# Graph layer on one Trainium2 core: pair-weight copy in another order, router logits formed the other way round, first edge scores ahead of the value products

**Trace summary.** The page is one execution under the profiler, slowest core; times in us unless marked ns, Lnnn a source line. Parts: engine busy times, 40 slices in busy tenths (PEclk is TensorE's granted clock), DMA queues, the critical chain, the costliest instruction groups (busy, mean ns, idle before and its releaser), DMA issues.

```text
span 1142.0 us, 15877 instructions
## 1 busy us (share of the span) xinstructions
PE 1016.0 (89%) x5993; PEld 757.4 (66%) x5993; DVE 681.2 (60%) x1282; ACT 562.8 (49%) x915; POOL 278.9 (24%) x237
## 2 busy tenths in 40 slices
PE   2989978799999998799999778789999988999894
PEld 2966557788887655698889556569887643444341
DVE  7766767776674676745344688766445462344244
ACT  2467535432345763463323799936440112666571
POOL 6103000144544454454420243300000050000004
PEclk9999999899999999999999899999999789999997
DMA  8986201132233211223329254121420955669925
GB/s 248 260 223 224 101 1 38 38 76 75 51 92 76 39 2 2 39 49 84 88 65 233 69 150 115 46 70 44 146 72 3 407 150 181 217 198 359 375 92 163
DMA packets 97482, 141.68 MB, mean 124 GB/s; under 512 B 47379, under 2 KB 47501, under 8 KB 96783
## 3 DMA queue, kind: packets, MB, share of 16 engines
q1 hardware_dynamic: 38798, 84.03, 21.4%
q0 software_dynamic: 49568, 40.52, 16.0%
q10 hardware_dynamic: 9042, 16.13, 4.4%
HBM read 111.57 MB, written 28.88 MB: 123 GB/s over the span
## 4 chain that ended last, share of the span: by engine, by line
PE 60%; DVE 16%; ACT 13%; issue 5%; DMA 2%; POOL 1%; SPq 1%; ACTq 1%; POOLq 0%; DVEq 0%
PE bank L490 17%; PE bank L775 14%; PE bank L479 5%; PE bank L875 5%; PE bank L562 2%; PE bank L889 2%; ACT EXPB L1303 2%; PE bank L802 2%; DVE WLOW L1520 2%; PE bank L588 2%; DMA EWS<-in_L_ffn_expert_w_dram 1%; PE bank L838 1%; ACT TRB L1316 1%; PE bank L642 1%; ACT EXPB L1264 1%
## 5 line engine op out<-in xcount | busy, mean ns | idle before, releaser
L1055 POOL DMA_INDIRECT pair_table<-ATTRS,idx x80 | 168.4, 2105 | 291.7 <-DMA pair_table<-ATTRS,idx 187.9
L490 PE MATMUL bank<-YHIGH,WHIGH 128*128 128x314 f32 (+1 forms) x576 | 181.5, 315 | 12.0 <-DVE YLOW L1514 5.5
L490 PE MATMUL bank<-YHIGH,WLOW 128*128 128x314 f32 (+1 forms) x576 | 178.2, 309 | 0.0
L490 PE MATMUL bank<-YLOW,WHIGH 128*128 128x314 f32 (+1 forms) x576 | 178.2, 309 | 0.0
L490 PEld LDWEIGHTS bank<-YHIGH,WHIGH 128*128 128x128 f32 x576 | 110.8, 192 | 16.4 <-issue 11.1
L490 PEld LDWEIGHTS bank<-YLOW,WHIGH 128*128 128x128 f32 x576 | 110.5, 192 | 0.2
L490 PEld LDWEIGHTS bank<-YHIGH,WLOW 128*128 128x128 f32 x576 | 110.4, 192 | 0.0
L1340 ACT ACTIVATE ARENA<-bank,COLS 128x314 f32<-128x314 f32 (+1 forms) x96 | 49.7, 522 | 121.3 <-PE bank L490 121.3
L875 PE MATMUL bank<-EWS,ZB 128*64 x288 | 99.8, 490 | 2.1 <-ACT EW1B L1413 1.3
L775 PE MATMUL bank<-WHIGH,HTHIGH 128*125 128x512 f32 x240 | 95.5, 398 | 0.0
L775 PE MATMUL bank<-WHIGH,HTLOW 128*125 128x512 f32 x240 | 94.6, 394 | 0.0
(11 more groups left out here) (338 smaller groups left out, 2165.7 us busy)
## 6 DMA issues: line engine op xcount, KB each, us to landing
EWS<-in_L_ffn_expert_w_dram SPq DMA_DIRECT2D x16, 1536.0 KB, 13.2
W<-in_L_mix_W_dram SPq DMA_DIRECT2D x16, 1024.0 KB, 5.2
EWS<-in_L_ffn_expert_w_dram SPq DMA_DIRECT2D x16, 768.0 KB, 14.6
pair_table<-zero POOLq DMA_DIRECT2D x5, 2441.4 KB, 42.2
ARENA<-pair_table POOLq DMA_DIRECT2D x5, 2187.5 KB, 12.2
W<-in_L_gnn_W_dram SPq DMA_DIRECT2D x8, 1024.0 KB, 5.1
YT<-turn_rows ACTq DMA_DIRECT2D x34, 194.0 KB, 5.8
slot_in<-zero POOLq DMA_DIRECT2D x18, 256.0 KB, 4.0
```

The costliest lines, as they stand in the source:

```text
L490: ins = pe.matmul(b[:, 0:n], Wp[:, w, k, m * 128:(m + 1) * 128], X[:, k, n0:n0 + n], start=(k == 0 and i == 0), stop=(k == KD - 1 and i == 2))
L1055: pool.indirect_dma_start(out=pair_table[:, :], out_offset=bass.IndirectOffsetOnAxis(ap=idx[:, j:j + 1], axis=0), in_=VC[:, j, :], in_offs ...
```

**Timings so far.**

| | us |
|---|---|
| median of 3 runs (1148.75 to 1152.48) | 1152.09 |
| profiled execution, its own time | 1143.89 |
| its span | 1142.0 |
| graph layer's value products (window 624.9 to 639.5) | 14.6 |
| the 20 pairs' beginning (639.5 to 666) | 26.5, of them PE 18.82, DVE 23.22, ACT 21.18 busy |
| the 20 pairs' later part (666 to 746) | 80.0, of them PE 63.14, DVE 62.34, ACT 76.15 busy, granted TensorE clock 1.00 |
| router's logits (888.6 to 897.3) | 8.7, granted TensorE clock 0.50 |
| first shared products (897.3 to 911) | 13.7, granted TensorE clock 0.79 |
| rest of the shared expert (911 to 959) | 48.0, of them PE 41.74 |
| expert turns (959 to 1142) | 183.0, of them PE 162.42 |

**Task.**

```python
# graph layer: 10000 edges, 8 heads of 64
qkv = (layer_norm(x) @ Wqkv + bqkv).reshape(N, 3, H, DH)
logits = einsum('ehd,ehd->eh', q[src] * D**-0.5, k[dst])
a = logits + edge_attr_8 + edge_attr_8_n2
e = exp(a - segment_max(a, dst)[dst])
agg = segment_sum(v[src] * (e / segment_sum(e, dst)[dst])[:, :, None], dst)
...
# expert layer
z = swiglu5(xf @ shared_w1 + shared_b1) @ shared_w2 + shared_b2
w, idx = top_k(softmax(xf @ gate_w + gate_b), 2)      # gate_w: 512 x 16
y = sum over the two experts of w * (swiglu5(xf @ w1[e] + b1[e]) @ w2[e] + b2[e])
```

**Modification.** The two heads of a pair stay interleaved in the copy of the weights, and DVE reads every second element. Scores of pair 0 are issued ahead of the five value products; the score banks and the banks of the transposes and messages trade places in PSUM; DVE does pair 0's mask, negation and weights between the value drains. In the router the gate weights (32 columns, doubled on one side) are the stationary operand and the tokens stream, with up to four tiles in four column groups; ACT copies the result, PE turns it back after half a tile of the shared expert. In the shared expert the product with the experts' second bias is issued before the wait for ACT's copy, and the first expert turn's token transposes ahead of the last tile's products.

```diff
-        APART = [x.rearrange("p (e n) -> p e n", e=2) for x in (...)]
+        APART = [x.rearrange("p (n e) -> p n e", e=2) for x in (...)]
...
-        S_BANKS = [bank_rows[0:P, 4 + 2 * e:6 + 2 * e, :]...]
-        PT_BANKS, AGG_BANK = banks[0:3], banks[3]
+        S_BANKS = [bank_rows[0:P, 2 * e:2 + 2 * e, :]...]
+        PT_BANKS, AGG_BANK = banks[4:7], banks[7]
...
-                if L == GNN:                       # PE, after the k products
-                    chunk_ready(c0 + 2)
-                    for t in range(T):
-                        values(t)
...
                     ready(RA, ("k", L, KD - 1, 1))
-                    ready(RV, ("v", L, T - 1))
+                    ready(RV, ("q", L, KD - 1, 1))
...
-                    for j in range(GP + 4):
+                    scores(0)
+                    chunk_ready(c0 + 2)
+                    for t in range(T):
+                        values(t)
+                    ready(RV, ("v", L, T - 1))
+                    scores(1)
+                    probs_turned(0)
+                    scores(2)
+                    for j in range(3, GP + 4):
                         if 0 <= j - 4:
                             gather_messages(j - 4)
-                        if 0 <= j - 3 < GP:
+                        if 0 < j - 3 < GP:
                             probs_turned(j - 3)
                         if j < GP:
                             scores(j)
...
-            b = bank_for(RV, ("gate",))
-            for t in range(T):
+            b = bank_for(RA, ("gate",))
+            for tiles in (range(4), range(4, T)):
                 for k in range(KD):
-                    ins = pe.matmul(b[0:P, t * NE:(t + 1) * NE], YT[:, k, t * P:(t + 1) * P], GATEW[:, k, :], ...)
+                    for t in tiles:
+                        g, n0 = t % 4, P * (t // 4)
+                        ins = pe.matmul(b[32 * g:32 * g + 2 * NE, n0:n0 + P], GATEW[:, k * NE:(k + 2) * NE], YT[:, k, t * P:(t + 1) * P],
+                                        ..., tile_position=(0, 32 * g))
...
-            shared_hidden(0)
+            shared_half(0, 0)
+            b = bank_for(RV, ("logits",))
+            ready(RA, ("gate",))
+            pe.transpose(b[0:P, 0:128], LT[:, 0:P], ident[:, :])
+            pe.transpose(b[0:P, 128:128 + 2 * NE], LT[0:2 * NE, P:2 * P], ident[0:2 * NE, 0:2 * NE]).then_inc(vec_filled, 1)
+            shared_half(0, 1)
             shared_hidden(1)
...
-                ready(RA, ("st", t))
                 ready(RA, ("cwt", 1))
                 b = bank_for(RV, ("so", t))
                 pe.matmul(b[0:P, :], CWT[:, t * P:(t + 1) * P], EB2, start=True, stop=False)
+                ready(RA, ("st", t))
+                if t == T - 1:
+                    turn_tokens(0)
...
-                        nc.scalar.copy(APART[j % 3], PAIRW[dt % 2][:, :, 2 * hp:2 * hp + 2].rearrange("p s e -> p e s"))
+                        nc.scalar.copy(APART[j % 3], PAIRW[dt % 2][:, :, 2 * hp:2 * hp + 2])
...
+            b = fill_of(("gate",))                # ACT
+            nc.scalar.copy(LT[:, 0:P], b[:, 0:P])
+            nc.scalar.copy(LT[0:2 * NE, P:2 * P], b[0:2 * NE, P:2 * P]).then_inc(act_drained, 1)
...
-                if L == GNN:                       # DVE
-                    for t in range(T):
-                        take_v(t)
...
+                    mask(0)                        # DVE
+                    negate(0)
+                    take_v(0)
+                    take_v(1)
+                    weigh(0)
+                    weigh(1)
+                    invert(0)
+                    take_v(2)
+                    low_part(WPER * L + 3)
+                    take_v(3)
+                    take_v(4)
+                    for j in range(1, GP + 1):     # mask, weigh, negate, weigh, invert, take_last_blocks as before
...
-                        if j in (1, 2, 6):
-                            low_part(WPER * L + {1: 3, 2: 4, 6: 5}[j])
+                        if j in (2, 6):
+                            low_part(WPER * L + {2: 4, 6: 5}[j])
```

More of the change, by code:

```diff
@@ L219, in gps_layer @@
         PAIRW = [ARENA[0:P, s * 5000:(s + 1) * 5000].rearrange("p (s h) -> p s h", h=H) for s in range(2)]
-        APART = [x.rearrange("p (e n) -> p e n", e=2) for x in (EXPB[0:P, 0:2 * N], EXPB[0:P, 2 * N:4 * N], ATTRS[0:P, 0:2 * N])]
+        APART = [x.rearrange("p (n e) -> p n e", e=2) for x in (EXPB[0:P, 0:2 * N], EXPB[0:P, 2 * N:4 * N], ATTRS[0:P, 0:2 * N])]
         AGG = ZB[:, 0:KD * N].rearrange("p (k n) -> p k n", k=KD)
-        TS = [YTFREE[0:P, s * N:(s + 1) * N] for s in range(4)]
-        TS += [ROWB[:, 1].rearrange("p j d -> p (j d)")[:, s * N:(s + 1) * N] for s in range(2)]
+        TS = [ROWB[:, 1].rearrange("p j d -> p (j d)")[:, s * N:(s + 1) * N] for s in range(2)]
+        TS += [YTFREE[0:P, s * N:(s + 1) * N] for s in range(4)]
         PT = TRB[0:P, 0:2 * N].rearrange("p (e s d) -> p e s d", e=2, s=T)
@@ L237, in gps_layer @@
         banks = [bank_rows[:, i, :] for i in range(8)]
-        S_BANKS = [bank_rows[0:P, 4 + 2 * e:6 + 2 * e, :].rearrange("p b n -> p (b n)")[:, 0:N] for e in range(2)]
-        PT_BANKS, AGG_BANK = banks[0:3], banks[3]
+        S_BANKS = [bank_rows[0:P, 2 * e:2 + 2 * e, :].rearrange("p b n -> p (b n)")[:, 0:N] for e in range(2)]
+        PT_BANKS, AGG_BANK = banks[4:7], banks[7]
         act_filled, act_drained = sem("act_filled"), sem("act_drained")
@@ L285, in gps_layer @@
         SACT = FREE[0:P, 2320:2328]
-        GATEW = FREE[:, 2328:2392].rearrange("p (k e) -> p k e", k=KD)
+        GATEW = ATTRS[:, 0:(KD + 1) * NE]
+        LT = TRB[:, 1024:1024 + 2 * P]
         EWS = nc.alloc_sbuf_tensor_at("EWS", [128, S1 * EW1_WORDS + S2 * EW2_WORDS], F32, offset=offset["QK"] + 4 * 2392)
@@ L790, in _ @@
             ready(RA, ("yf", 0, 2, 3))
-            wait(gate_loaded, 16 * 5)
-            b = bank_for(RV, ("gate",))
-            for t in range(T):
+            wait(gate_loaded, 16 * 6)
+            b = bank_for(RA, ("gate",))
+            for tiles in (range(4), range(4, T)):
                 for k in range(KD):
-                    ins = pe.matmul(b[0:P, t * NE:(t + 1) * NE], YT[:, k, t * P:(t + 1) * P], GATEW[:, k, :], start=(k == 0), stop=(k == KD - 1))
-            ins.then_inc(vec_filled, 1)
+                    for t in tiles:
+                        g, n0 = t % 4, P * (t // 4)
+                        ins = pe.matmul(b[32 * g:32 * g + 2 * NE, n0:n0 + P], GATEW[:, k * NE:(k + 2) * NE], YT[:, k, t * P:(t + 1) * P],
+                                        start=(k == 0), stop=(k == KD - 1), tile_position=(0, 32 * g))
@@ new lines, in _, with turn_tokens, shared_half @@
+            ins.then_inc(act_filled, 1)
+            def turn_tokens(b):
+                s = b % 2
+                pe.wait_ge(xg_loaded[s], 16 * (b // 2 + 1))
+                if b >= 2:
+                    pe.wait_ge(xgt_ready, b - 1)
+                for k in range(KD):
+                    ins = pe.transpose(XT_BANK[s][:, k * 128:(k + 1) * 128], XG[s][:, k * 128:(k + 1) * 128], ident[:, :])
+                ins.then_inc(xt_filled, 1)
+            def shared_half(t, half):
+                b = bank_for(RV, ("sh", t, half))
+                for k in range(KD):
+                    ins = pe.matmul(b[0:P, 0:NI], YT[:, k, t * P:(t + 1) * P], SW1[:, k, half * NI:(half + 1) * NI],
+                                    start=(k == 0), stop=(k == KD - 1))
+                ins.then_inc(vec_filled, 1)
@@ L798, in shared_hidden @@
             def shared_hidden(t):
                 for half in range(2):
[L800 to L804, removed]
-            wait(ffn_w_loaded, 16 * 3)
-            shared_hidden(0)
+                    shared_half(t, half)
@@ L841, in _ @@
             ready(RV, ("so", T - 1))
[L843 to L850, removed]
             def turn_hidden(b):
@@ L893, in _ @@
             pe.wait_ge(routed, 1)
-            turn_tokens(0)
             for b in range(TURNS + 1):
@@ L947, in _ @@
                     sp.wait_ge(agg_filled, GP)
-                    sp.dma_start(GATEW, A["L0_ffn_gate_w"].rearrange("(k p) n -> p k n", p=128)).then_inc(gate_loaded, 16)
+                    gate_w = A["L0_ffn_gate_w"].rearrange("(k p) n -> p k n", p=128)
+                    sp.dma_start(GATEW[:, NE:].rearrange("p (k e) -> p k e", k=KD), gate_w).then_inc(gate_loaded, 16)
+                    sp.dma_start(GATEW[:, 0:NE], gate_w[:, 0, :]).then_inc(gate_loaded, 16)
                     sp.dma_start(GATEB, A["L0_ffn_gate_b"].partition_broadcast(P)).then_inc(gate_loaded, 16)
@@ L1302, in weights_of_pair @@
                             wait(p_ready, 2 * (j - 3) + 2)
-                        nc.scalar.copy(APART[j % 3], PAIRW[dt % 2][:, :, 2 * hp:2 * hp + 2].rearrange("p s e -> p e s")).then_inc(weights_apart, 1)
+                        nc.scalar.copy(APART[j % 3], PAIRW[dt % 2][:, :, 2 * hp:2 * hp + 2]).then_inc(weights_apart, 1)
                     weights_of_pair(0)
@@ L1424, in _ @@
```

(68 more changed lines are left out.)

**Predicted.** ACT was taken to pace the edge attention from about pair 5, with DVE ending last after the change. Savings of 13 (pairs), 4 (start), 2 to 3 (router) and 5 to 6 us (shared expert) were summed as 24: 1152 to 1128, range 1118 to 1141.

**After the run.** Change in run time: -2.4%.

The changed kernel takes 1123.57 us, the median of four runs (1122.31 to 1125.5); the kernel before took 1151.59 us over four runs by then. The ratio is 0.9762, with a 95% interval of 0.9739 to 0.9786: 28 us faster. The profiled execution after took 1122.31 us, its span is 1120.3 us.

A forecast was written before the change was run, and what follows sets the result against it.

The forecast's parts named there:

- The copy becomes as fast as a cast of adjoining elements, 1.3 to 1.5 us: Edge attention, ACT's pair-weight copy: 2.53 us falls to 1.3 to 1.5 with two neighbours read together; ACT needs about 3.8 a pair.
- DVE then needs 4.0 us a pair, 13 us less over 14 pairs: Edge attention from about pair 5: DVE ends last at 4.0 us a pair, saving 0.9 on each of some 14 pairs.
- Pair 0 and a subtraction under the value products save 4 us: Start of edge attention: pair 0 and one weight subtraction pass while PE forms the values; 4 us saved.
- The router gives 2 to 3 us: Router's products: 8.55 us to about 4, but the low clock, lasting into the shared products, may keep half the gain.
- The shared expert's order gives 5 to 6 us: Shared tiles each lose a 0.56 us wait, the first about 2; expert turns begin a transpose and copy earlier (1.4 us).
- The way to the slower side: DVE's two multiplications double, about 5.3 us a pair; start's and router's gains lost: 1158 us. Slower by over 0.3%: 0.03.

**Why the prediction was right, and where it was not.**

The prediction was 1128 us, 24 us less than before, in a range of 1118 to 1141; measured were 1123.57, 28 us less. The main cause is the pair-weight copy on ACT: with it alone put back the kernel took 1139.03 us, 16.5 us more (give or take 3.8). The router's form gave 7.8 us (give or take 4.4), the shared expert's order 3.9 (give or take 3.9), and the early scores 1.5 (give or take 3.6) in time, 3.6 us by the trace. That 24 lies near 28 is in part luck, as two misses ran against each other: between the profiles of before and after, values and pairs gave 14.2 us where 17 were forecast, and router and shared expert 14.0 where 7 to 9 were. The terms add up to 24 to 26 us; the sum took their lower ends.

- **The copy becomes as fast as a cast of adjoining elements, 1.3 to 1.5 us.** It took 1.37 us where it had taken 2.55. The reason given, two neighbours read together, was half of it: with the reads in pairs but the writes into two planes the copy took 2.44 us. The Trainium skill, page "SBUF — State Buffer", section "Door 1: The DMA port swizzle", has lines of 16 bytes, of which two accesses or more in a row are needed for full bandwidth. By that rule, taken for reads and for writes alike, either side alone would hold the copy back, and the three measured copies agree (2.55, 2.44 and 1.37 us). No run varied the distances, so that these lines are the reason isn't shown.
- **DVE then needs 4.0 us a pair, 13 us less over 14 pairs.** DVE did become the busiest engine (57.61 of 60.92 us), but this step was mis-sized: 4.35 us a pair, 8.7 us less, by the profiles of before and after (69.59 and 60.92 us from pair 5 to pair 19). Ten of the fourteen steps from one pair to the next took 3.73 to 4.06 us, as said. The other four are what the sum had too small. One took 6.43 us, with a third weight subtraction of 2.77 us in it, for which the sum had nothing. The kernel before has it in the same place, on a DVE that was busy for only 56.38 of 69.59 us:

```profile
674.07 2.55 DVE L1520 TENSOR_TENSOR WLOW<-W,WHIGH 128x2048 fp32r<-128x2048 f32 x1
```

  The other three begin a tile, where DVE makes the tile's mask: 4.73 us, and twice 5.51 us, where it had to wait for ACT's copy of that tile first. VectorE after the change:

```profile
671.84 2.77 DVE L1545 TENSOR_TENSOR WLOW<-W,WHIGH 128x2048 fp32r<-128x2048 f32 x1
...
694.23 0.41 DVE L1777 COPY TRB<-bank 125x250 f32<-125x250 f32 x1
695.26 1.04 DVE L1792 TENSOR_SCALAR TRB<-EXPB 125x625 f32<-125x625 f32 x1 [0.62 <-ACT EXPB L1322]
696.34 0.81 DVE L1798 CUSTOM_DVE_ANT_0 ROWB<-bank,TRB 125x625 f32<-125x625 f32 x1
```

  The subtraction stands between pairs 6 and 7, and a wait of 0.62 us and a mask of 1.04 us between pairs 11 and 12; the sum had 0.12 us a pair for the masks. The copy was worth 16.5 us in the medians nevertheless, and part of what is above 8.7 lies in stretches of low clock. Of four profiles with a copy of 2.4 us or more, three had stretches with a granted clock of 0.57 to 0.72 between pair 5 and pair 19, and their stage of values and pairs took 126.9 to 130.9 us (126.2 in the fourth); with the short copy none of four had any there, and the stage took 112.0 to 115.6. With the copy alone put back, such stretches go with some 2 us between pair 5 and pair 19 and with part of another 3.1 us behind them. Whether it is the short copy that keeps the clock up wasn't tried by itself.
- **Pair 0 and a subtraction under the value products save 4 us.** With the beginning alone put back the pairs' stage was 3.6 us longer, and with the old copy and the new beginning pair 5 still came 3.4 us earlier than before. In the medians it is within the noise.
- **The router gives 2 to 3 us.** It gave 7.8. The step that failed is that the low clock would last into the shared products and eat half the gain. The granted clock was 0.50 at the router's first product in all eight profiles. With the old form it was back at 1.00 only 13 to 15 us later, and the shared expert's products of two tiles took 13.56 us with that form alone put back; they took 10.9 in the changed kernel. With 32 stationary columns and 125 streamed ones in four groups it was back at 1.00 within five us, and the router's products took 3.1 to 3.5 us instead of 8.55 (about 4 were forecast). That the groups run side by side is what the Trainium skill says on the page "TensorEngine Tiling (Array Packing)", section "Key Properties", "Tiles operate independently"; the trace agrees: in the kernel with the pairs' beginning put back the 40 instructions took 3.51 us at the clock 0.50, while six of 512 columns took 2.84 us at 1.00, by which 40 of 125 columns one behind the other would take an estimated 4.6 us even at 1.00.
- **The shared expert's order gives 5 to 6 us.** It gave 3.9 by the medians and 5.1 by the trace, in other pieces than forecast: tile 0 gave 2.4 net instead of 2, each later tile 0.6 as forecast, and the earlier transpose and copy nothing instead of 1.4. In tile 0 ACT now copies ahead of the next tile's sigmoid, which belongs to the change though the cut diff leaves it out; with the old order put back PE waited 2.05 us for that copy, and the six products behind it took 4.34 us instead of 2.84, where the granted clock had fallen to 0.50. The first expert product comes after DVE's last drain in either order; from the last tile's bias product on both take 6.1 us.
- **The way to the slower side**, DVE halved by reading every second weight, did not come: its multiplications took 0.80 to 0.81 us at the median before and after.

**What to carry to other kernels.**

Here one engine was busy for 69.2 of 69.6 us, and the order of its reads and writes was worth more than the earlier start of its first pair (16.5 us against 1.5 in the medians and 3.6 by the trace); both sides of its copy had to run over neighbours. Count the rare items of a loop (the mask of every fourth pair, a subtraction in one pair) where they fall, with their waits, and not spread thin over all rounds. A single profile can be several us off its kernel's usual run: the two profiles of the unchanged kernel differ by 9.1 us, with mean granted clocks of 0.975 and 0.966.

**What the runs showed of the hardware that was not expected.**

- With the granted clock at 0.50 and TensorE counted as busy at every moment, the router's 40 instructions of 16 streamed columns (8.55 us) and a part of the wide products behind them passed before the clock was back at 1.00, 13 to 15 us after the first of them; with 125 columns streamed in four groups it was back within five us. What makes the difference isn't shown.
- POOL's division of two rows took 1.55 us as a rule, but 3.5 to 3.6 us in all six places of the profiles before and after where DVE's weight subtraction ran at the same time; that subtraction took 2.27 to 2.79 us there, 2.3 elsewhere at the median.
- ScalarE's copy of 1250 elements took 2.44 us with writes that jump, nearly as long as with reads that jump (2.55 us), against 1.37 us with pairs on both sides.
